# Where the expert rows meet their gate and base: per expert tile, or in a pass behind the tiles

### What is the reference?

```python
def _L0_ffn_ref(x, w1s, w2s, w3s, W1, W2, W3, Wg):
    xf = x.reshape(-1, C)
    shared = geglu(xf, w1s, w2s, w3s)
    idx = jnp.argmax(xf @ Wg, axis=-1)
    final = jnp.zeros_like(xf)
    for e in range(N_EXPERTS):
        y = geglu(xf, W1[e], W2[e], W3[e])
        final = final + jnp.where((idx == e)[:, None], y, 0.0)
    return (shared + final).reshape(B, T, C)
...
    x = x + ga * _L0_attn_ref(layernorm(x) * (1 + ca) + sa, ...)
    h = layernorm(x) * (1 + cb) + sb
    x = x + gb * _L0_ffn_ref(h, ...)
```

### What does the change do?

Gate rows and base rows go to one DRAM tensor, `sum_rows`, which holds both for each token: the gates behind the scans, each group's base when it is ready. For every expert tile GpSimd gathers the tile's rows of it by token number into one of two buffers, VectorE multiplies the down product by the gate and adds the base, and GpSimd scatters the result to the output; rows whose number is past the last token are left out by a bounds check. The pass behind the tiles goes. The zero rows behind each region are written by SyncE with plain transfers, whose address is read into a register, in place of indirect ones.

```diff
@@ buffers
+        e_sum = keep[:, NT * D:NT * D + 4 * D].rearrange("p (r k d) -> p r k d", r=2, k=2)
...
-        tail_f, tail = sb("tail_f", [P, NE]), sb("tail", [P, NE], U32)
-        number, row_idx = sb("number", [P, TILES]), sb("row_idx", [P, 2], U32)
+        tail = sb("tail", [P, NE], I32)
+        number, row_idx = sb("number", [P, TILES]), sb("row_idx", [P, 2, 2], U32)
...
-        ys_rows = nc.dram_tensor("ys_rows", (NUMBERS * P, D), F32, kind="Internal").ap()
+        sum_rows = nc.dram_tensor("sum_rows", (NT * P, 2, D), F32, kind="Internal").ap()
+        out_rows = out.rearrange("b s d -> (b s) d")
@@ -347,10 +349,23 @@
                     if has_a and n == NS - 3:
                         bc_out(g + 1, 1 - q)
 
+            sum_v = sum_rows.rearrange("(t p) k d -> p t k d", p=P)
+
+            def gates_out():
+
+                sp.wait_ge(s["gate_read"], B // 4)
+                for t in range(S // P):
+                    load(sum_v[:, t::S // P, 1, :], gate_b[:, :, :], "gates_out")
+
+            def base_out(j):
+                sp.wait_ge(s["base_ready"], j + 1)
+                load(sum_v[:, j * TG:(j + 1) * TG, 0, :], x_all[:, j * TG:(j + 1) * TG, :], "base_out")
+
             bc_out(0, 0)
             groups(body)
 
 
+            gates_out()
             sp.wait_ge(s["u_ready"], G)
             for e in range(NE):
                 load(e_w2[:, e, :], io["L0_ffn_W2"][e, :, :], "late_experts_in")
@@ -365,6 +380,13 @@
                 load(e_w1[:, e, :], io["L0_ffn_W1"][e, :, :], "experts_in")
 
 
+            sp.wait_ge(s["pool_setup"], POOL_SETUP + 2)
+            sp.wait_ge(s["tail_idx"], 1)
+            for e in range(NE):
+                row = sp.value_load(tail[0:1, e:e + 1], min_val=0, max_val=(NE - 1) * REG + B * S)
+                load(xs_rows[bass.ds(row, P), :], blank[:, e, :], "tails_out")
+            for j in range(G - 1):
+                base_out(j)
             sp.wait_ge(s["tables"], 1)
             sp.wait_ge(s["scattered"], 16 * NT)
             sp.wait_ge(s["tails_out"], 16 * NE)
@@ -376,22 +398,14 @@
                 positive(sp, s["numbered"], k - U + 1)
                 sp.dma_start(xt[:, k % U, :], xs_rows[bass.ds(row, P), :]).then_inc(s[f"xt_in{k % U}"], 16)
 
-            for k in range(TILES):
+            for k in range(U):
+                load_tile(k)
+            base_out(G - 1)
+            for k in range(U, TILES):
                 load_tile(k)
 
             for r in range(2):
                 sp.wait_ge(s[f"ys_out{r}"], 16 * ((TILES + 1 - r) // 2))
-            sp.wait_ge(s["base_ready"], G)
-            y_v = ys_rows[0:NT * P, :].rearrange("(t p) d -> p t d", p=P)
-            for j in range(G):
-                load(y_rows[:, j * TG:(j + 1) * TG, :], y_v[:, j * TG:(j + 1) * TG, :], f"gathered{j}")
-
-            out_v = out.rearrange("b (t p) d -> p (b t) d", p=P)
-            for j in range(G):
-                sp.wait_ge(s["final_sum"], j + 1)
-                sp.dma_start(out_v[:, j * TG:(j + 1) * TG, :], x_all[:, j * TG:(j + 1) * TG, :]).then_inc(s["out_done"], 16)
-            sp.wait_ge(s["out_done"], 16 * G)
-
 
 
         @block.gpsimd
@@ -474,26 +488,36 @@
             c_scatter(G - 1)
 
 
-            pool.wait_ge(s["tail_idx"], 1)
-            for e in range(NE):
-                pool.indirect_dma_start(out=xs_rows, out_offset=bass.IndirectOffsetOnAxis(ap=tail[:, e:e + 1], axis=0),
-                                        in_=blank[:, e, :], in_offset=None).then_inc(s["tails_out"], 16)
-
-
-            def store(k):
+            def fetch(k):
+
                 b = k % 2
-                apart(pool)
                 positive(pool, s[f"ys_out{b}"], 16 * (k // 2))
                 pool.wait_ge(s["numbered"], k + 1)
-                pool.tensor_copy(row_idx[:, b:b + 1], number[:, k:k + 1]).then_inc(s["row_idx"], 1)
-                apart(pool)
+                pool.tensor_copy(row_idx[:, b, 0:1], number[:, k:k + 1])
+                pool.tensor_scalar(row_idx[:, b, 1:2], number[:, k:k + 1], float(B * S - 1), None, ALU.min)\
+                    .then_inc(s["row_idx"], 1)
                 pool.wait_ge(s["row_idx"], k + 1)
-                pool.wait_ge(s["yo"], k + 1)
-                pool.indirect_dma_start(out=ys_rows, out_offset=bass.IndirectOffsetOnAxis(ap=row_idx[:, b:b + 1], axis=0),
-                                        in_=yo[:, b, :], in_offset=None).then_inc(s[f"ys_out{b}"], 16)
-
+                positive(pool, s["summed"], k - 1)
+                pool.indirect_dma_start(out=e_sum[:, b, :, :].rearrange("p k d -> p (k d)"), out_offset=None,
+                                        in_=sum_rows.rearrange("n k d -> n (k d)"),
+                                        in_offset=bass.IndirectOffsetOnAxis(ap=row_idx[:, b, 1:2], axis=0))\
+                    .then_inc(s[f"sum_in{b}"], 16)
+
+            def store(k):
+
+                b = k % 2
+                pool.wait_ge(s["summed"], k + 1)
+                pool.indirect_dma_start(out=out_rows, out_offset=bass.IndirectOffsetOnAxis(ap=row_idx[:, b, 0:1], axis=0),
+                                        in_=yo[:, b, :], in_offset=None, bounds_check=B * S - 1, oob_is_err=False)\
+                    .then_inc(s[f"ys_out{b}"], 16)
+
+            pool.wait_ge(s["gates_out"], 16 * (S // P))
+            pool.wait_ge(s["base_out"], 16 * G)
             for k in range(TILES):
-                store(k)
+                fetch(k)
+                if k > 0:
+                    store(k - 1)
+            store(LAST)
 
 
         @block.tensor
@@ -1397,8 +1421,7 @@
             for n in range(NS):
                 steps(n, G, 0, False, False, True)
                 if n == 13:
-                    link(dve.tensor_scalar(tail_f[:, :], base[:, :], pid[:, :], None, ALU.add))
-                    dve.tensor_copy(tail[:, :], tail_f[:, :]).then_inc(s["tail_idx"], 1)
+                    dve.tensor_copy(tail[:, :], base[:, :]).then_inc(s["tail_idx"], 1)
                 elif n == 14:
                     tables()
 
@@ -1415,7 +1438,10 @@
             def e_out(k):
                 dve.wait_ge(s["down_ps"], k + 1)
                 positive(dve, s[f"ys_out{k % 2}"], 16 * (k // 2))
-                dve.tensor_copy(yo[:, k % 2, :], bank[2][:, 0:D]).then_inc(s["yo"], 1)
+                dve.wait_ge(s[f"sum_in{k % 2}"], 16 * (k // 2 + 1))
+                tt(yo[:, k % 2, :], bank[2][:, 0:D], e_sum[:, k % 2, 1, :], ALU.mult).then_inc(s["yo"], 1)
+                dve.wait_ge(s["yo"], k + 1)
+                tt(yo[:, k % 2, :], yo[:, k % 2, :], e_sum[:, k % 2, 0, :], ALU.add).then_inc(s["summed"], 1)
 
             def e_step(k, before, behind):
                 e_prod_t(before)
@@ -1428,14 +1454,6 @@
             e_out(LAST)
 
 
-            for j in range(G):
-                rows = y_rows[:, j * TG:(j + 1) * TG, :]
-                dve.wait_ge(s[f"gathered{j}"], 16)
-                g4 = gate_b[:, GB * j:GB * (j + 1), :].unsqueeze(2).broadcast_to([P, GB, TG // GB, D])
-                tt(rows.rearrange("p (b t) d -> p b t d", b=GB), rows.rearrange("p (b t) d -> p b t d", b=GB), g4, ALU.mult)\
-                    .then_inc(s["weighted"], 1)
-                dve.wait_ge(s["weighted"], j + 1)
-                tt(x_all[:, j * TG:(j + 1) * TG, :], x_all[:, j * TG:(j + 1) * TG, :], rows, ALU.add).then_inc(s["final_sum"], 1)
 
 
 _INS = ["L0_attn_hidden_states", "L0_attn_in_proj_w", "L0_attn_conv_w", "L0_attn_conv_b", "L0_attn_x_proj_w",
```

More of the change, by code:

```diff
@@ L86, in build @@
             "e_dve", "tail_idx", "tails_out", "tables", *(f"xt_in{r}" for r in range(U)), "xt_read", "ext", "up1_ps", "up2_ps",
-            "gelu_done", "prod_done", "prodt_ps", "prodt", "down_ps", "yo", "numbered", "row_idx", "ys_out0", "ys_out1",
-            *(f"gathered{j}" for j in range(G)), "weighted", "final_sum", "out_done",
+            "gelu_done", "prod_done", "prodt_ps", "prodt", "down_ps", "yo", "gated", "summed", "numbered", "row_idx", "ys_out0", "ys_out1",
+            "gates_out", "base_out", "sum_in0", "sum_in1",
         )
@@ L474, in _ @@
             c_scatter(G - 1)
-            pool.wait_ge(s["tail_idx"], 1)
-            for e in range(NE):
-                pool.indirect_dma_start(out=xs_rows, out_offset=bass.IndirectOffsetOnAxis(ap=tail[:, e:e + 1], axis=0),
-                                        in_=blank[:, e, :], in_offset=None).then_inc(s["tails_out"], 16)
+            def fetch(k):
+                b = k % 2
+                positive(pool, s[f"ys_out{b}"], 16 * (k // 2))
+                pool.wait_ge(s["numbered"], k + 1)
+                pool.tensor_copy(row_idx[:, b, 0:1], number[:, k:k + 1])
+                pool.tensor_scalar(row_idx[:, b, 1:2], number[:, k:k + 1], float(B * S - 1), None, ALU.min)\
+                    .then_inc(s["row_idx"], 1)
+                pool.wait_ge(s["row_idx"], k + 1)
+                positive(pool, s["summed"], k - 1)
[3 more added lines that the diff above has]
```

(11 more changed lines are left out.)

### What does the profiler show before the change?

The page is one execution under the profiler, slowest core; times in us unless marked ns, Lnnn a source line. Parts: engine busy times, 40 slices in busy tenths (PEclk is TensorE's granted clock), DMA queues, the critical chain, the costliest instruction groups (busy, mean ns, idle before and its releaser), DMA issues.

```text
span 868.9 us, 9173 instructions
## 1 busy us (share of the span) xinstructions
PE 713.8 (82%) x2486; PEld 360.2 (41%) x2486; DVE 697.8 (80%) x813; ACT 498.1 (57%) x988; POOL 400.4 (46%) x273
## 2 busy tenths in 40 slices
PE   4738669889987987998798799878887649999990
PEld 2413224444434443444344355333342326566560
DVE  4389999999999999899999989999963434544545
ACT  4586767777677777767777776755523322222220
POOL 2034564566457455645745564475560142333330
PEclk9669999999999999999999999999999679999996
DMA  7343554335344433535444453445475011111107
GB/s 206 69 124 109 142 123 101 120 108 149 100 118 130 106 120 108 138 98 127 124 116 111 110 141 99 120 124 136 112 230 194 6 49 34 44 38 37 44 22 200
DMA packets 69778, 95.36 MB, mean 110 GB/s; under 512 B 7072, under 2 KB 30832, under 8 KB 69728
## 3 DMA queue, kind: packets, MB, share of 16 engines
q1 hardware_dynamic: 67200, 89.57, 38.4%
q0 software_dynamic: 2528, 5.20, 1.7%
HBM read 84.57 MB, written 10.18 MB: 109 GB/s over the span
## 4 chain that ended last, share of the span: by engine, by line
PE 44%; DVE 28%; ACT 14%; issue 6%; POOL 4%; DMA 2%; SPq 1%; DVEq 0%; POOLq 0%; ACTq 0%
DVE hs L1299 13%; PE bank L589 8%; PE bank L668 8%; PE bank L756 8%; DVE bx L1290 8%; PE bank L770 5%; ACT da L989 5%; PE bank L654 3%; POOL hc L443 3%; PE bank L548 2%; PE bx L763 2%; DVE a_or_experts L1169 1%; PE bank L578 1%; ACT tmp_c L848 1%; SPq L287 1%
## 5 line engine op out<-in xcount | busy, mean ns | idle before, releaser
L443 POOL TENSOR_TENSOR hc<-hs,bcs 128x1024 f32<-128x1024 f32 x128 | 301.2, 2354 | 280.7 <-DVE bx L1290 260.9
L1299 DVE TENSOR_TENSOR_SCAN hs<-da,bx 128x1024 f32<-128x1024 f32 x128 | 292.3, 2284 | 3.2
L668 PE MATMUL bank<-hc,ident 128*128 128x512 f32 x512 | 246.2, 610 | 46.1 <-POOL hc L443 46.0
L989 ACT ACTIVATE da<-dt,neg_a 128x510 f32<-128x510 f32 x256 | 163.1, 708 | 10.4 <-DVE dt L1195 6.2
L668 PEld LDWEIGHTS bank<-hc,ident 128*128 128x128 f32 x512 | 94.3, 192 | 175.9 <-issue 103.0
L1290 DVE TENSOR_TENSOR bx<-keep,bcs 128x1024 f32<-128x1024 f32 x128 | 157.9, 1233 | 5.8 <-DVE hs L1299 0.5
L945 ACT ACTIVATE act_c<-bank 128x512 f32<-128x512 f32 x64 | 38.1, 595 | 80.0 <-PE bank L589 79.8
L492 POOL DMA_INDIRECT ys_rows<-hs,row_idx x39 | 38.0, 974 | 92.9 <-ACT number L1073 87.2
L453 POOL DMA_INDIRECT xs_rows<-h_tok,slot x32 | 39.2, 1226 | 67.1 <-DVE slot L1265 41.8
L1413 DVE COPY da<-bx 128x512 f32<-128x512 f32 x39 | 26.9, 691 | 42.1 <-PE bx L763 41.9
L1072 ACT ACTIVATE hs<-bx 128x128 f32<-128x128 f32 x39 | 10.8, 277 | 87.0 <-PE bx L752 87.0
(11 more groups left out here) (210 smaller groups left out, 1000.0 us busy)
## 6 DMA issues: line engine op xcount, KB each, us to landing
bcs<-bc_rows SPq DMA_DIRECT2D x128, 512.0 KB, 4.8
a_or_experts<-in_L_ffn_W SPq DMA_DIRECT2D x16, 256.0 KB, 5.7
hs<-xs_rows SPq DMA_DIRECT2D x39, 64.5 KB, 1.8
x_all<-in_L_attn_hidden_states SPq DMA_DIRECT2D x8, 256.0 KB, 5.3
bcs<-in_L_ffn_W SPq DMA_DIRECT2D x8, 256.0 KB, 5.8
keep<-ys_rows SPq DMA_DIRECT2D x8, 256.0 KB, 5.0
out<-x_all SPq DMA_DIRECT2D x8, 256.0 KB, 3.8
sh_rows<-sh_stage SPq DMA_DIRECT2D x7, 256.0 KB, 5.1
```

The lines of the kernel that those rows point to most:

```text
L443: pool.tensor_tensor(hc[:, n % RING_P], hs[:, n % RING_H], bcs[:, n % RING_C, 1].unsqueeze(1).broadcast_to([P, H, GT]), ALU.mult)\
L668: last = mm(Y[h][:, :], ident[:, :], hc[:, n % RING_P, h, :], start=False, stop=(n == NS - 1))
L989: last = f(da[:, n % RING_A, h, :, 1:S], dt[:, q, h, :].rearrange("p (b t) -> p b t", b=GB)[:, :, 1:S], ACT.Exp, scale=neg_a[:, h, n:n + 1])
L1299: dve.tensor_tensor_scan(hs[:, n % RING_H].rearrange("p h t -> p (h t)"), da[:, n % RING_A].rearrange("p h b t -> p (h b t)"), bx[:, :], 0 ...
```

### How fast was the old version?

| what | value |
|---|---|
| time, median of 3 runs | 877.8 us (876.19 to 878.27) |
| profiled execution, its own time | 870.63 us |
| its span on the core | 868.9 us |
| busy in the span: TensorE, VectorE, ScalarE, GpSimd | 713.8, 697.8, 498.1, 400.4 us |
| mean granted TensorE clock | 0.951 of full |

### Did it help?

The kernel now needs 4.5% more time.

The changed kernel takes 916.27 us (median of 4 runs, 914.12 to 918.21), the kernel before 877.0 us (median of 4, 874.75 to 878.27). The ratio is 1.045, with a 95% interval of 1.0414 to 1.0486: 39 us slower. The profiled execution of the kernel before was 6.4 us faster than its median, that of the changed kernel 1.2 us faster, so their spans differ by 44.4 us and the medians by 39.

What follows compares the result with a forecast made beforehand. The prediction took TensorE to bound the old expert loop, and a serial GpSimd chain with each store's landing to bound the new one. 877.8 + 53 (loop) - 16.6 (tail) = 914 us, range 897 to 934.

Steps and rivals of the forecast that it cites:

- Its mechanism: Expert loop, GpSimd: fetch of tile k+1 waits for tile k-1's store to land, a serial chain of 4.8 us against 3.43.
- The step from 4.8 us per tile to +53 us: Expert loop: GpSimd's chain of 4.8 us replaces TensorE's 3.43, about 1.4 us more for each of 38 repeats.
- the 0.78: Expert loop, GpSimd: time from a semaphore to the start of an indirect transfer, 0.78 us per tile.
- The 0.1: Expert loop, GpSimd: estimated wake-up after the store's landing, about 0.1 us per tile.
- the change removes 16.6 us of tail: Behind the loop: gather, weighted sums and output, from last landing at 852.35 to span's end at 868.9, go: 16.6 us saved.
- tails and base rows are even: Ahead of the loop: eight tail scatters, 1.26 us apiece, leave GpSimd; SyncE issues tails and base rows instead; net zero.
- VectorE's extra addition: Expert loop, VectorE: one more addition per tile, some 0.3 us, hidden under GpSimd's chain.
- The way to the other side: Expert loop: landing wait already covered, TensorE keeps 3.43 us per tile, only the tail counts: 861 us; chance of faster 0.07.

### Why was the prediction right?

The prediction was 914 us: 877.8 for the kernel before, 53 more for the loop over the tiles, 16.6 less for the tail that goes. Measured were 916.27 us. Its mechanism held: each tile now waits for a landing. That the sum came within 2.3 us is in part luck: the loop's term was 5.4 us too large, the saving at the tail 8.1 us too large, 1.7 us were left out, and these cancel in part.

- **The main cause: each tile waits for its predecessor's landing.** The changed kernel fetches tile k+1 before it stores tile k, and the fetch waits until the store of tile k-1 has landed, since both use one half of a two-fold index buffer. So the landing, the two index operations, the gather's issue and the next store's issue form one serial chain on GpSimd, and the store-to-store period went from 3.40 to 4.66 us, 47.6 us over 38 periods. With four index buffers and a wait for the store four tiles back, and the same transfers and arithmetic, the period was 3.44 us and the kernel took 870.25 us, some 45 us less than with the wait. With the four buffers and the old wait it took 911.21 us (one execution). That settles the cause: not the second indirect transfer and not the arithmetic on VectorE, which are the same with and without the wait; and not TensorE's clock, 0.94 in the loop with the wait and 0.99 without, since TensorE's busy time there differs by 7.5 us only.
- **The step from 4.8 us per tile to +53 us: slightly too large.** The loop grew by 47.6 us. The prediction added per tile a landing of 2.24 us, 0.1 for a wake-up, 0.40 for two index operations, 0.78 from a semaphore to the gather's start, 0.97 for its issue and a gap of 0.30. In the trace the cast starts 2.57 us after the store on average (waits of 1.55 us, 54.4 / 35, behind an issue of 1.02), the two operations take 0.46, the gather starts 0.28 behind them, and its issue and the gap are 1.05 and 0.30: 4.66 in all. So the term that was most off is the 0.78, read where GpSimd waited for VectorE; behind GpSimd's own operation it is 0.28. The landing was a little longer than assumed. The 0.1 was an estimate without a row, and no run shows it by itself. The Trainium skill, in "DMA: Bandwidth & Descriptors", section "Anatomy of one DMA — SWDGE (gpsimd) path", gives a GpSimd transfer a fixed cost of about 2.0 us, mostly completion and not setup. The trace is near the total, with a landing 2.4 us after the store's start in the median; of the split it shows only that the issue fills the first 1.02 us and that more than half lies behind it.
- **The step "the change removes 16.6 us of tail": half right.** The gather, the weighted sums and the output pass did go. But the prediction let the kernel end with the last landing, while it ends with a drain of GpSimd, an instruction of its sequencer at the program's end, which runs until 10.1 us after the start of the last store. Only 8.5 us were saved. Before, a drain of 7.7 us stood there as well, hidden under the pass that was removed. One extra indirect scatter behind the finished output of the old kernel cost 6.1 to 11.4 us, although it had landed 2.3 us after its start.
- **The step "tails and base rows are even": held as far as the first expert product.** The eight indirect transfers left GpSimd, and SyncE's tails and base rows took their place. From the last group's first scatter to the first expert product are 20.8 us before (692.12 to 712.95) and 20.8 after (695.63 to 716.47).
- **What it left out:** 1.7 us from there to the first store. Of these, 0.4 lie between the start of the first down product and the store, most of it VectorE's extra addition (0.3), which the prediction took as hidden. For the other 1.3 two causes came last within 0.03 us of each other and were not separated: the first gather, which waits for the last base rows, landed at 724.52, and the first down product ended at 724.55, after TensorE's granted clock had stayed at 0.50 until 722 (before, it was 1.00 from 716 on). The profiled executions also differ by 3.5 us ahead of all this, 3.2 of them before anything of the change had run and in two stretches in which only the changed kernel's execution had a clock of 0.50; that is no part of the change's cost.
- **The way to the other side** was a covered landing and 861 us. With the landing taken off the path the kernel took 870.25 us, against 875.1 for the kernel before: faster by 0.44 to 0.89%, and a smaller gain than 861 promised, since a drain of 10.3 us still stands at its end.

### What carries over to other kernels?

When a loop on one engine both fetches for the next tile and stores for the last one, list for each wait how many tiles back its event lies and what was issued in between. Here a buffer of a few bytes per partition, reused every second tile, put a full landing into every turn; two more copies of it, and the wait moved two tiles further back, gave back some 45 us, and the copies without the new wait some 3 us in one execution. An engine that is half idle can still set the pace; a small added operation whose cost shows up in the total tells it. And before counting a removed last stage as gained, look at what runs beneath it.

### What was not expected of the hardware?

GpSimd ends a program with a drain that begins 0.2 us ahead of its last indirect transfer's start: 7.74 us in the kernel before, 7.80 with one scatter more, and 10.28 to 10.29 in the changed kernel and its three variants. It is over some 5 to 8 us after the data have landed. The lengths go with the number of indirect transfers in the whole program, 79, 80 and 110, but the 110 also hold gathers and bounds checks that the others lack, and which of these makes the drain longer was not tried.

Small copies on GpSimd of 0.17 us each, with nothing between them to wait for, started 0.12 us apart.

TensorE's granted clock fell to 0.50 at different times in executions with the same work. Between 575 and 628 us it fell twice in the profiled execution of the changed kernel and stayed at 1.00 in that of its variant with four buffers and the old wait. Each fall put the scan steps behind it back by some 1.7 us against the kernel before.
